# A zero row in the table of edge sums, a second buffer for the second fetch, and another order for the first groups

### Which function is being tuned?

```python
# x [10000,512], src/dst [2500] (dst sorted, denser at low numbers)
row, col = concat(src, arange(N)), concat(dst, arange(N))   # edges and self loops
dis = rsqrt(segment_sum(ones, row))                          # degree
h = layernorm(x) @ W.T + b                                   # 512 x 512
x = x + relu(segment_sum(dis[row] * dis[col] * h[row], col))
n = layernorm(x)
p = softmax(n @ gate_w.T); top 4 of 16 experts; softmax of the four values
x = x + sum_e combine_e * (gelu(n @ w1_e + b1_e) @ w2_e + b2_e)   # 16 experts, 32 wide
      + mean over 2 shared experts of the same form
```

### What does the change do?

Row 0 of the table is now a row of zeros, written once by a small DMA, and the sums stand from row 1 on. The index of a node or edge without a sum is 0, so every one of the 125 rows of an indirect DMA is read and written; the memsets of `u_tile` and `sums`, the index copies, and the operations that made the out-of-range indices are gone. The fetch of group 1 goes to a buffer of its own (`u_aside`, which lies in `blocks`); the fetch of group 2 waits only until group 0 has used its rows. The LayerNorm scalars of groups 0 and 1 are worked out ahead of the first fetch. TensorE interleaves the transposes of group 1 with the matmuls of group 0, `body(0)` starts without group 2's transposes, which now stand inside `ffn1` of `body(0)`, and in `body(0)` VectorE does `x_turn(1)` where it did `add_edges(3)` and `z_turn(3)`, and these two later. Parts of the rest of the setup are reordered.

```diff
-    table = nc.dram_tensor("edge_sums", [NE, D], F32, kind="Internal").ap()
+    table = nc.dram_tensor("edge_sums", [NE + 1, D], F32, kind="Internal").ap()
...
+        u_aside = blocks[:, :, :, :, :].rearrange("p a c j r -> p (a c j r)").rearrange("p (j d) -> p j d", d=D)
+        def u_rows(g):
+            return u_aside if g == 1 else u_tile
...
+            sp.dma_start(table[0:1, :].rearrange("a (p d) -> p (a d)", d=J), zero4[:, :]).then_inc(zero_row_in, 16)
...
-            def clear_prior(s):
-                if s >= 2:
-                    pool.wait_ge(table_in, 64 * (s - 1))
-                gp.memset(sums[0:P, s % 2, :, :], 0.0).then_inc(prior_clear, 1)
...
             def gather_prior(s):
-                pool.wait_ge(prior_clear, s)
-                pool.wait_ge(prior_rows, 4 * s)
+                if s == 1:
+                    pool.wait_ge(zero_row_in, 16)
+                pool.wait_ge(prior_rows, 3 * s)
                 pool.wait_ge(table_in, 64 * s)
...
-            clear_prior(3)
             dis_quarter(2)
+            dis_quarter(3)
             gather_prior(3)
-            dis_quarter(3)
...
-            def rows_for(g):
-                after(pool, z_ready, J * g)
-                gp.tensor_copy(row_idx[0:P, :], table_row[0:P, slice(g * J, (g + 1) * J)]).then_inc(idx_copied, 1)
-                gp.memset(u_tile[0:P, :, :], 0.0).then_inc(u_zeroed, 1)
-                pool.wait_ge(idx_copied, g + 1)
-                pool.wait_ge(u_zeroed, g + 1)
-                gp.tensor_tensor(sc1[0:P, 12, :], dis[0:P, slice(g * J, (g + 1) * J)], zero4[0:P, :], ALU.add).then_inc(ln1_done, 1)
...
             def fetch(g):
+                if g == 2:
+                    pool.wait_ge(z_ready, J)
+                elif g > 2:
+                    pool.wait_ge(z_ready, J * g)
                 for j in range(J):
-                    gp.indirect_dma_start(u_tile[0:P, j, :], None, table,
-                                          bass.IndirectOffsetOnAxis(row_idx[0:P, j:j + 1], 0),
+                    gp.indirect_dma_start(u_rows(g)[0:P, j, :], None, table,
+                                          bass.IndirectOffsetOnAxis(table_row[0:P, g * J + j:g * J + j + 1], 0),
...
             def ln1(g):
                 pool.wait_ge(st1_done, J * (g + 1))
+                after(pool, z_scaled, J * g)
...
             def first():          # GpSimd
-                pool.wait_ge(rows_ready, 2)
-                pool.wait_ge(main_free, 1)
-                rows_for(0)
                 pool.wait_ge(s_ready, 4)
                 ln1(0)
+                ln1(1)
+                pool.wait_ge(rows_ready, 1)
+                pool.wait_ge(main_free, 1)
                 pool.wait_ge(table_in, 64 * NS)
                 fetch(0)
-                rows_for(1)
-                ln1(1)
                 fetch(1)
+                fetch(2)
                 ln2(0)
-                rows_for(2)
                 ln1(2)
-                fetch(2)
                 ln2(1)
-                rows_for(3)
                 fetch(3)
...
             def body(g):          # VectorE
+                if g == 0: z_low(2, 0..1)
...
+                if g == 0: z_low(2, 2..3)
                 gate_combine(g)
-                if g + 3 < G:
+                if g == 0:
+                    x_turn(1)
+                elif g + 3 < G:
                     add_edges(g + 3)
                     z_turn(g + 3)
...
                     residual1(g + 2, 3)
+                if g == 0:
+                    add_edges(3)
+                    z_turn(3)
                 residual2(g, 0)
...
             def first():          # TensorE
-                for g in range(2):
-                    for j in range(J):
-                        turn_z(g, j)
-                    for j in range(J):
-                        gnn(g, j, 0)
-                        gnn(g, j, 1)
                 for j in range(J):
-                    turn_z(2, j)
-                for j in range(J):
-                    turn_xn(j)
+                    turn_z(0, j)
+                whole(0, 0)       # whole(g, j) is gnn(g, j, 0) and gnn(g, j, 1)
+                whole(0, 1)
+                turn_z(1, 0)
+                whole(0, 2)
+                turn_z(1, 1)
+                whole(0, 3)
+                turn_z(1, 2)
+                whole(1, 0)
+                turn_z(1, 3)
+                whole(1, 1)
+                whole(1, 2)
+                turn_xn(0)
+                turn_xn(1)
+                whole(1, 3)
+                turn_xn(2)
+                turn_xn(3)
...
             def body(g):          # TensorE
                 ffn1(g, MC)
                 for m in range(MC):
                     ffn1(g, m)
+                    if g == 0 and m < 2:
+                        turn_z(2, 2 * m)
+                        turn_z(2, 2 * m + 1)
```

More of the change, by code:

```diff
@@ L41 @@
 ROUND = 12582912.0
-NOWHERE = 1048576.0
 LOWEST = -3.0e38
@@ L66, in gnn_moe @@
     CW = LOW + E
-    LN1, LN2 = 13, 12
+    LN1, LN2 = 12, 12
     XS = 5
@@ L139, in gnn_moe @@
         newest = sb("newest", [128, NS, T], F32, early)
-        no_edge = sb("no_edge", [128, T], F32, early)
-        prior_f = sb("prior_f", [128, 2, NB], F32, early)
+        prior_f = sb("prior_f", [128, NB], F32, early)
         prior_row = sb("prior_row", [128, NB], U32, early)
@@ L223, in gnn_moe @@
         prior_in = [sem(f"prior_in{i}") for i in range(K)]
-        prior_clear, sum_ready, table_in = sem("prior_clear"), sem("sum_ready"), sem("table_in")
+        sum_ready, table_in, zero_row_in = sem("sum_ready"), sem("table_in"), sem("zero_row_in")
         x_loaded = [sem(f"x_loaded{i}") for i in range(XS)]
@@ L228, in gnn_moe @@
         last_stored = sem("last_stored")
-        u_zeroed, u_in, idx_copied = sem("u_zeroed"), sem("u_in"), sem("idx_copied")
+        u_in, u_aside_in = sem("u_in"), sem("u_aside_in")
         st1_done, ln1_done = sem("st1_done"), sem("ln1_done")
@@ L294, in _ @@
             sp.dma_start(gb[:, :], gnn_b.rearrange("(c p) -> p c", p=128), allow_slow_non_contiguous=True).then_inc(w_in, 16)
+            sp.wait_ge(consts, 10)
+            sp.dma_start(table[0:1, :].rearrange("a (p d) -> p (a d)", d=J), zero4[:, :]).then_inc(zero_row_in, 16)
             sp.wait_ge(b1_clear, 1)
@@ L301, in write_sums @@
                     sp.wait_ge(sum_ready, K * s + b_end)
-                    rows_v = table[(K * s + b_start) * P:(K * s + b_end) * P, :].rearrange("(i q) d -> q i d", q=P)
+                    rows_v = table[(K * s + b_start) * P + 1:(K * s + b_end) * P + 1, :].rearrange("(i q) d -> q i d", q=P)
                     for rows in (slice(0, HALF), slice(HALF, P)):
@@ L347, in first @@
                 write_sums(NS - 1)
-                sp.wait_ge(u_in, 16 * J)
                 sp.wait_ge(main_free, 1)
@@ L361, in first @@
                 load(NS)
-                move_x(1)
             def body(g):
+                if g == 0:
+                    move_x(1)
                 if 1 <= g and g + XS - 1 < G:
@@ L422, in _ @@
             gp.tensor_copy(expert_of[:, :, :], expert_f[:, :, :]).then_inc(consts, 1)
-            table_end = pool.snap(pool.to_reg(NE - 1))
+            table_end = pool.snap(pool.to_reg(NE))
             def gather_edges(b):
@@ L444, in edge_scalars @@
                 gp.tensor_scalar(e_sc[0:P, 4, cols], e_sc[0:P, 3, cols], -1.0, None, ALU.mult).then_inc(e_scalars, 1)
-            def clear_prior(s):
-                if s >= 2:
-                    pool.wait_ge(table_in, 64 * (s - 1))
-                gp.memset(sums[0:P, s % 2, :, :], 0.0).then_inc(prior_clear, 1)
             def gather_prior(s):
-                pool.wait_ge(prior_clear, s)
-                pool.wait_ge(prior_rows, 4 * s)
+                if s == 1:
+                    pool.wait_ge(zero_row_in, 16)
+                pool.wait_ge(prior_rows, 3 * s)
                 pool.wait_ge(table_in, 64 * s)
                 for i in range(K):
-                    gp.indirect_dma_start(sums[0:P, s % 2, i, :], None, table[0:s * SB, :],
+                    gp.indirect_dma_start(sums[0:P, s % 2, i, :], None, table[0:s * SB + 1, :],
                                           bass.IndirectOffsetOnAxis(prior_row[0:P, K * s + i:K * s + i + 1], 0),
-                                          bounds_check=s * SB - 1, oob_is_err=False).then_inc(prior_in[i], 16)
+                                          bounds_check=s * SB, oob_is_err=False).then_inc(prior_in[i], 16)
             def dis_quarter(n):
@@ L475, in _ @@
             gather_prior(1)
-            clear_prior(2)
             edge_scalars(3)
@@ L500, in half_rstd @@
                 tt(t[0:P, 8, :], t[0:P, 7, :], neg_half[0:P, 0:J], ALU.pow).then_inc(done, 1)
[L502 to L509 removed]
             def fetch(g):
+                if g == 2:
+                    pool.wait_ge(z_ready, J)
+                elif g > 2:
+                    pool.wait_ge(z_ready, J * g)
                 for j in range(J):
[L513 to L515 removed]
```

(130 more changed lines are left out.)

13 lines of the change are left out of this document (removed).

### What does the profiler show before the change?

The page is one execution under the profiler, slowest core; times in us unless marked ns, Lnnn a source line. Parts: engine busy times, 40 slices in busy tenths (PEclk is TensorE's granted clock), DMA queues, the critical chain, the costliest instruction groups (busy, mean ns, idle before and its releaser), DMA issues.

```text
span 964.2 us, 12379 instructions
## 1 busy us (share of the span) xinstructions
PE 884.5 (92%) x3936; PEld 717.8 (74%) x3936; DVE 766.3 (79%) x1695; ACT 421.2 (44%) x716; POOL 384.4 (40%) x705
## 2 busy tenths in 40 slices
PE   6456466899999999999999999999999999999997
PEld 6346355688888788887888878888788888888775
DVE  6767848698897988988889889798897988967553
ACT  2373333545454444454444544445344453543331
POOL 8888757542342432424324243242442423111000
PEclk9677778699999999999999999999999999999999
DMA  6845270224353353533535335254353443430311
GB/s 165 186 139 151 66 168 11 50 56 132 74 152 91 98 138 74 150 87 96 145 71 148 110 77 151 66 144 124 70 151 82 119 130 69 105 91 5 87 44 43
DMA packets 74904, 99.22 MB, mean 103 GB/s; under 512 B 44083, under 2 KB 44083, under 8 KB 69840
## 3 DMA queue, kind: packets, MB, share of 16 engines
q1 hardware_dynamic: 49080, 89.01, 35.1%
q0 software_dynamic: 25760, 9.42, 4.5%
HBM read 55.06 MB, written 25.60 MB: 84 GB/s over the span
## 4 chain that ended last, share of the span: by engine, by line
PE 83%; POOL 7%; DVE 4%; issue 3%; DMA 2%; ACT 1%; POOLq 0%; DVEq 0%
PE ps L1352 29%; PE ps L1375 23%; PE ps L1327 22%; PE ps L1368 4%; PE ps L1393 2%; POOL x_tile L427 1%; POOL sums L456 1%; PE ps L1333 1%; DVE z_tile L974 1%; DMA x_tile<-in_x,node_u 1%; POOL u_tile L513 1%; PE ps L1382 1%; DMA u_tile<-edge_sums,row_idx 1%; PE ps L1258 1%; DMA sums<-edge_sums,prior_row 1%
## 5 line engine op out<-in xcount | busy, mean ns | idle before, releaser
L488 POOL TENSOR_TENSOR sc<-st 125x4 f32<-125x4 f32 x40 | 10.9, 272 | 322.5 <-DVE st L968 196.8
L1375 PE MATMUL ps<-w_hi,h_hi 128*125 128x512 f32 x320 | 126.7, 396 | 1.1 <-DVE h_lo L1040 1.1
L1375 PE MATMUL ps<-w_hi,h_lo 128*125 128x512 f32 x320 | 126.4, 395 | 0.0
L1375 PE MATMUL ps<-w_lo,h_hi 128*125 128x512 f32 x320 | 126.4, 395 | 0.0
L513 POOL DMA_INDIRECT u_tile<-edge_sums,row_idx x80 | 107.0, 1337 | 35.9 <-issue 35.9
L1031 DVE TENSOR_TENSOR x_tile<-ps,x_tile 125x512 f32<-125x512 f32 x80 | 54.6, 683 | 81.4 <-PE ps L1375 79.1
L1352 PE MATMUL ps<-xT_hi,w_hi 128*128 128x500 f32 x400 | 112.8, 396 | 1.4 <-DVE xT_lo L1012 1.4
L1352 PE MATMUL ps<-xT_lo,w_hi 128*128 128x500 f32 x400 | 107.9, 392 | 0.0
L1352 PE MATMUL ps<-xT_hi,w_lo 128*128 128x500 f32 x400 | 107.9, 392 | 0.0
L657 ACT ACTIVATE xn_tile<-x_tile,sc 125x512 f32<-125x512 f32 x80 | 58.7, 805 | 101.4 <-POOL sc L539 95.2
L691 ACT ACTIVATE h_hi<-hid 128x500 fp32r<-128x500 f32 x80 | 48.4, 625 | 123.9 <-DVE hid L1036 120.0
(11 more groups left out here) (205 smaller groups left out, 1767.4 us busy)
## 6 DMA issues: line engine op xcount, KB each, us to landing
xn_tile<-blocks SPq DMA_DIRECT2D x304, 64.0 KB, 2.0
x_tile<-in_x SPq DMA_DIRECT2D x20, 896.0 KB
z_tile<-blocks SPq DMA_DIRECT2D x272, 64.0 KB
out<-x_tile SPq DMA_DIRECT2D x19, 896.0 KB
edge_sums<-sums SPq DMA_DIRECT2D x4, 672.0 KB
x_tile<-in_x SPq DMA_DIRECT2D x20, 104.0 KB
out<-x_tile SPq DMA_DIRECT2D x19, 104.0 KB
edge_sums<-sums SPq DMA_DIRECT2D x4, 448.0 KB
```

Source lines behind the costliest of these rows:

```text
L488: tt(t[0:P, 0, :], stats[0:P, :, 1], stats[0:P, :, 4], ALU.add).then_inc(done, 1)
L1375: op = t.matmul(ps[0:P, FFN2_BANK[j], :], lhs[:, m, j * P:(j + 1) * P], rhs[:, m, :], start=False, stop=m == MC - 1 and n == 2)
```

### How fast was the old version?

| | |
|---|---|
| median of 3 runs | 966.37 us (965.84 to 966.63) |
| the profiled execution, its time | 965.91 us |
| its span | 964.2 us |
| mean granted TensorE clock | 0.952 of full |
| TensorE busy | 884.5 us (92%) |
| VectorE busy | 766.3 us (79%) |
| ScalarE busy | 421.2 us (44%) |
| GpSimd busy | 384.4 us (40%) |
| TensorE busy, 100 to 125 us | 7.48 of 25 us |
| TensorE busy, 125 to 150 us | 17.43 of 25 us |
| TensorE busy, 150 to 175 us | 19.61 of 25 us |
| TensorE busy, 300 to 600 us | 300.00 of 300 us |

### Did it help?

New time over old: 1.004, so close to no change.

| | before | changed |
|---|---|---|
| median, 7 runs each | 965.78 us (965.26 to 966.63) | 969.67 us (968.07 to 971.59) |
| ratio | | 1.004, 95% interval 1.0028 to 1.0051 |
| span of the profiled execution | 964.2 us | 969.8 us |
| first fetch has landed | 126.46 us | 143.02 us |
| `body(0)` begins | 179.43 us | 177.36 us |

The change makes the kernel 0.4% slower, where I had forecast 956 us. The profiled execution of the changed kernel took 971.59 us, 1.9 more than the median; that of the kernel before took 965.91. This is the chain of waits of the changed kernel, 121 to 237 us (start us, length us, what), which answers to the earlier trace rows.

What follows compares the result with a forecast made beforehand. The prediction took the chain of waits ahead of TensorE's steady state as the bound. body(0) 13 us earlier, less 3 to 4 us for transposes and perhaps 1 us for z_turn(3), gave about 10 us gain: 956 us, 946 to 962.

Steps and rivals of the forecast that it cites:

- From 300 us on TensorE is busy without a gap, so only what lies ahead of the steady state can count.: Steady state from 300 us: memsets or waits taken from GpSimd there give nothing; only earlier time can change.
- The first fetch starts no earlier, perhaps 2 us later.: Setup: both sets of LayerNorm scalars and ScalarE's scaling of group 0 stand ahead of the first fetch, perhaps 2 us later.
- The memsets of the sums give up to 2 us back.: GpSimd ahead of the first fetch: two memsets of 2.25 us each leave its way, giving up to 2 us back.
- The first matmul at about 133 us, since one fetch of 256 KB needs about 1 us, less than its issue.: TensorE's start on group 0: first matmul at about 133 us against 131.83; a 256 KB fetch needs about 1 us.
- body(0) near 166 us.: First expert matmul: body(0) begins near 166 us, 13 us earlier, as second and third fetches no longer stand in the way.
- the term for the interleaving: From first matmul to body(0): 96 matmuls, 24.6 us, and some 7 us of transposes that VectorE and ScalarE follow.
- In body(0) 3 to 4 us for the transposes and 1 us for the later z_turn(3).: Inside body(0): group 2's transposes take back 3 to 4 us, later z_turn(3) and its move perhaps 1 us.
- Slower if the reads of one row of HBM are served one after another.: Early fetches and prior gathers: a 1 MB fetch takes some 20 us, kernel about 985 us; chance of slower overall 0.09.
- The sum, 956 us.: Whole kernel: a gain of about 10 us, giving 956 us, 946 to 962; chance of faster 0.87.

Runs made afterwards that it cites:

- the four other kernels in the new order that skip no rows: Changed kernel with loads held back (960.23 us), 125 rows of zeros (969.56 us), body(0) in the old order (962.84 us), or loads held back and body(0) in old order (954.86 us).
- the kernel with both repairs: Changed kernel with the w2, b2 and node loads held until both fetches landed, and body(0) in the old order: 954.86 us, ratio 0.989 to the kernel before.

### Why was the prediction wrong?

**The main cause.** The first fetch of table rows lands 16.5 us after its last issue, against 3.73 us before, and TensorE has nothing to do until it is there. Two things are needed for that. Every one of the 500 rows of a fetch is now read (2.06 MB for the first two fetches, where it was 0.44 MB), and the change takes out the wait that kept 3.65 MB of loads (w2, b2, two groups of nodes) behind the first fetch, so that both share the DMA engines. The loads go first: in 125 to 130 us they moved 1.16 MB and the fetch 0.04 MB. What is left of the first fetch then moves together with the second, which has its own buffer now and no longer waits; how much of the 16.5 us is the second fetch's was not tried. With the loads held back until the fetches had landed (and the steps that prepare w2 and b2 put later on VectorE and ScalarE to suit), the fetch landed after 5.4 us and the kernel took 960.2 us in place of 969.7. With the loads left where they are and the rows skipped as before it landed after 9.0 us and the kernel took 962.3 us. With the zero row in the old order, where the first fetch is alone, the fetch landed after 5.5 us, and the kernel took 969.87 us against 966.13, 3.7 us more.

The Trainium skill says under "DMA: Bandwidth & Descriptors", section "Issuing engines are not separate DMA queues", that transfers started by SyncE, ScalarE or GpSimd run on the same 16 engines and interleave. The trace agrees as to the shared engines: the last part of the same 1 MB fetch landed 5.4 us after its issue without SyncE's loads and 16.5 us after it beside them. It adds that the division was far from even, 98.5% of the engines' time to the loads and 4.1% to the fetch in 125 to 130 us.

**The second cause.** In `body(0)`, TensorE's work from its first expert matmul of the first group on, the change puts the addition and the block transpose of group 3 behind the residuals of group 2. The sixteen DMA moves that follow are issued from 214.0 us on, the last has landed at 227.1 us, and `x_turn(2)`, the block transpose that waits for them, stands in VectorE's order ahead of the additions that free TensorE's banks. TensorE waits 7.16 us, and its granted clock is 0.50 for the 6 us after that. With that order undone alone, the stretch from the start of `body(0)` to the end of this wait (before the change: to the start of `body(1)`, 42.4 us) went from 52.9 to 46.3 us and the kernel took 962.8 us; with both undone it took 954.9 us.

Point by point:

- *From 300 us on TensorE is busy without a gap, so only what lies ahead of the steady state can count.* Right for the full rows and the missing memsets (with the zero row in the old order the time from `body(1)` on is 742.3 us against 742.4), but wrong as a rule: the changed kernel takes 739.5 us there. TensorE is busy for 300.00 of 300 us in both, yet a group takes 39.51 us where it took 39.66, because the matmuls of the graph layer are a little shorter.
- *The first fetch starts no earlier, perhaps 2 us later.* Right in kind: its last issue is at 126.47 us against 122.70, 3.8 us later; in the four other kernels in the new order that skip no rows it is at 125.1 to 125.6 us, 2.4 to 2.9 us later, so about one of the 3.8 is this execution's.
- *The memsets of the sums give up to 2 us back.* Wrong: they are gone, but the three gathers of earlier sums now land in 5.5 us (median) in place of 3.0. With the zero row in the old order the last issue of the first fetch was at 123.18 us against 122.70: nothing was given back.
- *The first matmul at about 133 us, since one fetch of 256 KB needs about 1 us, less than its issue.* This is the step that failed: the landing of the first fetch, taken as if full rows and a removed wait left it where it was, was 16.5 us and not some 4 us after the last issue. The step took the share of the DMA engines as an average over the span and did not ask what else is in flight at the one moment that counts; the line of the change that lets the loads go early was not read. The first matmul came at 148.4 us. With the loads held back it came at 136.1 us.
- *body(0) near 166 us.* It began at 177.4 us. With the loads held back it began at 167.8 us, and at 167.2 us in the kernel with both repairs. From the first matmul to `body(0)` the forecast had 31.6 us (24.6 of matmuls and 7 of transposes, which makes 164.6 rather than 166) in place of 47.6, and the kernels took 29.0 (changed) and 31.7 (loads held back): the term for the interleaving was sized well. From the fetch's landing to `body(0)` 18.6 us were indeed saved; the late landing took 16.6 of them.
- *In body(0) 3 to 4 us for the transposes and 1 us for the later z_turn(3).* The first size fits: with the late move undone 3.9 us of the growth were left, for the transposes and whatever else is new there. The second was mis-sized: of the 10.5 us of growth the late move made 6.6 net, where 1 had been put down. One move is sixteen DMAs, and in the changed kernel they took 11.7 us to issue.
- *Slower if the reads of one row of HBM are served one after another.* That mechanism is not there: with 125 different rows of zeros the kernel took 969.6 us and the fetch was as late, 15.5 us. The case for slower came in by another door, the shared engines.
- *The sum, 956 us.* With both losses undone the kernel takes 954.9 us, but that does not prove the sum: about 3 us of this gain are the shorter groups of the steady state, which the sum did not have.

### What carries over to other kernels?

Before a wait is removed from a DMA queue, list what will then be in flight together with the transfer that the next stage waits for; a mean DMA share of 40% says nothing about the 20 us in which everything is issued. Sending full rows in place of setting a buffer to zero trades a memset that may be hidden for bytes that may not be, so try to hold bulk loads that are needed later until the transfer on the critical path has landed: here the loads went first although the fetch was issued while they ran. When a producer is put later in an engine's order, look at the DMA chain behind it and at what stands behind the wait for that chain: TensorE waited 7.16 us for two steps of VectorE, 5 us together, that had been moved, with 13 us of DMA moves behind them.

### What did the runs show of the hardware that I had not expected?

- Rows that an indirect DMA skips are not free: 25760 packets stand in the profile whether 9.42 or 29.57 MB are moved, and beside bulk loads a fetch of mostly skipped rows still took 9.0 us to land, against 3.73 us alone.
- Reading the same 2 KB of HBM some 100 times in one indirect DMA was no slower than reading 125 different rows (16.5 against 15.5 us to land, 969.67 against 969.56 us for the kernel). The 100 is an estimate: the 20 MB that came on top are 83% of the 11875 rows of the fetches and gathers.
- The DMA share is no measure of the bytes. In 135 to 140 us of the changed kernel, with nothing but the two late fetches in flight, the engines moved 158 GB/s at a share of 1.08; with the loads held back the same kind of fetch moved 162 GB/s at a share of 0.54 (125 to 130 us).
- Loads from SyncE's queue went ahead of GpSimd's fetches. In the changed kernel no packet of the first fetch, issued from 121.67 us on, stands before 128 us. With the zero row in the old order, the second fetch was issued from 135.86 us on, and q0 has no line before 140 us while the loads held 102.8% of the engines' time. What decides the order was not tried.
- From `body(1)` to the end the two kernels in the old order took 742.3 and 742.4 us, and the six in the new order 738.5 to 739.7 us. It lies in the steady state: of the groups that begin between 600 and 900 us one takes 39.66 to 39.70 us in the old order and 39.42 to 39.53 us in the new one, at a granted clock of 1.00 (the 2.4 GHz level) and with TensorE busy for 299 to 300 of 300 us in all of them. Two of the three kinds of matmul of the graph layer take 398 ns there and 394 to 395 ns here, first the kernel before, then the changed one, 300 to 900 us:

```profile
L1327 PE MATMUL ps<-wg_lo,zT_hi 128*125 128x512 f32 x240 | 66.3, 398 | 0.0
...
L1342 PE MATMUL ps<-wg_lo,zT_hi 128*125 128x512 f32 x240 | 65.5, 395 | 0.0
```

Which part of the change gives these 3 us stays open. It is not the missing memsets, since the kernel in the new order that kept them took 738.5 us, nor the zero row, since in the old order it took 742.3 us.
